# The experts of a two-layer kernel: fp32 products in place of three products of halves

## The chip, the cores and the metric

One Trainium2 chip, one of its NeuronCores. The metric is the device time of one execution in microseconds (us). Engines: PE is TensorE, PEld its weight load, DVE VectorE, ACT ScalarE, POOL GpSimd, SP the sync engine that issues most DMAs.

## The reference, cut to what matters

`x` is [2, 4096, 256]. Layer 0 is attention gated by a feed-forward net, layer 1 a selective scan gated by a mixture of experts. The change is in the mixture and in how its weights reach it:

```python
def _L1_ffn_ref(hidden_states, gate_w, Wg, Wu, Wd, Ws_g, Ws_u, Ws_d):
    ...
    logits = jnp.einsum('bsd,ed->bse', hidden_states, gate_w)
    scores = jax.nn.softmax(logits, axis=-1).transpose(0, 2, 1)
    topk_w, topk_idx = jax.lax.top_k(scores, cap)
    ...
    g = jnp.einsum('becd,efd->becf', x_tok, Wg)
    u = jnp.einsum('becd,efd->becf', x_tok, Wu)
    h = jax.nn.gelu(g, approximate=False) * u
    eo = jnp.einsum('becf,edf->becd', h, Wd) * topk_w[..., None]
    ...
    shared = jnp.einsum('bsf,fd->bsd', jax.nn.gelu(gs, approximate=False) * us, Ws_d)
    return out + shared
x = L0_attn_x
...
x = x + s * g
```

There are 16 experts of 512 tokens per batch row (`cap` is 512), and one shared expert that sees all 8192 tokens. All of it is float32.

## The kernel before, in words

Layer 0 runs per batch row: the feed-forward net, then attention over 32 tiles of 128 queries. Layer 1 is one long interleaved program.

**Two threads, one order.** `layer1_steps` (L2812) writes each engine's program from two generators: the scan (`scan_order`, L1359) and the experts (`moe_order`). One step of the scan is followed by one step of the experts (`pace.rate` is 1.0, and 1.3 only for a part of the choice of tokens), on every engine alike. So the order is written out by hand, every engine runs it in order, and semaphores do the waiting.

**The scan** goes in 512 *pairs* of states, two steps each: POOL multiplies a 128x1024 drive (L1596), ACT makes two decays of 128x512 (L1846), DVE scans two states (L1508), PE broadcasts the pair's C rows into a bank (`c_pair`, L1683), DVE multiplies (`scan_ch`, L1515), PE adds up eight 128x128 transposes (L1694). DVE's L1515 waits for `c_pair`, and the next `c_pair` waits for L1515.

**The experts** go in 48 *blocks* of 512 tokens: 16 of the shared expert, then, after the choice of tokens, 32 routed ones (16 experts, 2 batch rows). `pipeline` (L1928) starts a block every 19 steps, and a block takes 48, so two or three overlap. The tables at L1918 to L1923 say at which step of a block PE does what, and the other engines follow a step or more behind:

```python
TURN_AT = (7, 8)
LOGITS_AT = 13
GATE_AT = (17, 18, 19, 20)
UP_AT = (29, 31, 33, 35)
DOWN_AT = (40, 41, 43, 44)
FETCH_AT = (0, 4, 19)
```

*Turn* transposes 512x256 tokens in two banks (L2500). *Gate* and *up* make four 128x512 *fills* each (L2538 to L2540), *down* four of 128x256 (L2549 to L2551); shared blocks also make the logits (L2516 to L2518). All fills of both threads share two PSUM banks (`Fills`), so a fill waits until the fill two before it has been read out.

**Halves.** The kernel keeps every operand of these products as two tiles of type `float32r` (F32R in the code), `hi` a converted copy and `lo` what is left of the fp32 value, and each product is three matmuls: hi·hi, hi·lo, lo·hi. The halves are made as follows. For tokens: ACT copies the turned bank to `xt_hi` (L2160), DVE subtracts it for `xt_lo` (L2365). For hidden values: ACT copies the gate bank to `g` and applies Gelu (L2183, L2188), DVE multiplies by the up bank (L2381), ACT copies to `h_hi` (`upper`, L2194), POOL subtracts for `h_lo` (`lower`, L2286). For the weights of the gate: POOL. For the 51 matrices of the experts: during layer 0's attention, a matrix per tile, SP loads it, POOL splits it in two halves of 512 columns (L936, L938) and SP writes both to DRAM (`split_load`, `split_save`); layer 1 fetches both, `hi` and `lo` in rings of four (`fetch`, `wait_expert_slot`).

POOL also gathers the routed tokens (L2328) and scatter-adds the results (L2338) by indirect DMA.

Of the kernel before, what the change touches and what calls it, by code (L numbers as in the profile page):

```python
# [14 lines left out]
P = 128  # L15
# [669 lines left out]
class Attention(Stage):  # L685
# [4 lines left out]
    def __init__(self, nc, ctx, sems):  # L690
# [58 lines left out]
WEIGHTS = 3 * (EXPERTS + 1)  # L749
# [57 lines left out]
def attention_sync(e, w, k, ffn, b, a, g_dram, x1_dram, xn_dram, w_dram):  # L807
    x_dram = a["x"]

    def split_load(r):  # L810
        w.wait_ge(k.s_split, 4 * (r - 1))
        view = raw_weight(a, r)
        e.dma_start(k.w_raw[r % 2][:, :].rearrange("p (c n) -> p c n", c=view.shape[1]), view).then_inc(k.s_w_raw[r % 2], 16)

    def split_save(r):
        w.wait_ge(k.s_split, 4 * (r + 1))
        e.dma_start(w_dram[0][r], f32(k.w_hi[r % 2][:, :])).then_inc(k.s_w_saved[r % 2], 16)
        e.dma_start(w_dram[1][r], f32(k.w_lo[r % 2][:, :])).then_inc(k.s_w_saved[r % 2], 16)
# [112 lines left out]
def attention_gpsimd(e, w, k, consts, b):  # L931
    def split(r, half):
        raw, hi, lo = (t[r % 2][:, half * BANK:(half + 1) * BANK] for t in (k.w_raw, k.w_hi, k.w_lo))
        w.wait_ge(k.s_w_raw[r % 2], 16 * (r // 2 + 1))
        w.wait_ge(k.s_w_saved[r % 2], 32 * (r // 2))
        e.tensor_scalar(hi, raw, 1.0, 0.0, ALU.mult, ALU.add).then_inc(k.s_split, 1)  # L936
        w.wait_ge(k.s_split, 4 * r + 2 * half + 1)
        e.tensor_tensor(lo, raw, f32(hi), ALU.subtract).then_inc(k.s_split, 1)  # L938

    def residual(t):  # L940
        acc, x, n = k.acc[t % 2], k.x[t % 2], t // 2
        yield
        for half in range(2 if t < WEIGHTS else 0):
            split(t, half)
# [978 lines left out]
FETCH_AT = (0, 4, 19)  # L1923
# [19 lines left out]
class Experts(Stage):  # L1943
    def __init__(self, nc, ctx, sems):
# [6 lines left out]
        with ExitStack() as blocks:  # L1951
            room = Stage(nc, blocks, sems, "blocks")
            self.xt_hi = room.ring("moe_xt_hi", 2, [P, DC, CAPACITY], F32R)
            self.xt_lo = room.ring("moe_xt_lo", 2, [P, DC, CAPACITY], F32R)
            self.h_hi = room.sb("moe_h_hi", [P, HB, CAPACITY], F32R)
            self.h_lo = room.sb("moe_h_lo", [P, HB, CAPACITY], F32R)
# [24 lines left out]
        self.s_h_hi = self.sem("h_hi")  # L1981
        self.s_h_lo = self.sem("h_lo")
# [31 lines left out]
    def ws(self, kind):  # L2014
        return [t[kind][:, :].rearrange("p (c n) -> p c n", c=BLOCKS_OF[kind]) for t in (self.ws_hi, self.ws_lo)]

    def expert_w(self, r):

        return [t[r % 4][:, :].rearrange("p (c n) -> p c n", c=BLOCKS_OF[r % 3]) for t in (self.w_hi, self.w_lo)]
# [31 lines left out]
def moe_sync(e, w, k, fills, a, pace, xn_dram, acc_dram, list_dram, w_dram, last):  # L2051
# [5 lines left out]
    def prepare():  # L2057
        e.dma_start(k.gate_raw[:, :, :], a["gateT"].rearrange("(c p) n -> p c n", p=P)).then_inc(k.s_gate_raw, 16)
        load(0)
        for kind in range(3):  # L2060
            for half, slot in enumerate((k.ws_hi[kind], k.ws_lo[kind])):
                e.dma_start(f32(slot[:, :]), w_dram[half][3 * EXPERTS + kind]).then_inc(k.s_ws[kind], 16)
            yield
# [27 lines left out]
    def fetch(r):  # L2091
# [5 lines left out]
        for half, slot in enumerate((k.w_hi[r % 4], k.w_lo[r % 4])):  # L2097
            e.dma_start(f32(slot[:, :]), w_dram[half][r]).then_inc(k.s_w[r % 4], 16)
# [10 lines left out]
def moe_landings(k):  # L2109
# [4 lines left out]
        (sem, 32) for sem in k.s_ws] + [(sem, 32 * 3 * EXPERTS // 4) for sem in k.s_w]  # L2114
# [856 lines left out]
```

## Time and profile before

| | us |
|---|---|
| runs (3) | 4620.27, 4620.67, 4626.92; median 4620.67 |
| profiled execution | 4625.5, its span 4623.7 |
| layer 0 | 0 to about 2000 |
| layer 1, shared blocks | about 2040 to 2650 |
| choice of tokens | about 2650 to 3020 |
| routed blocks | about 3020 to 4480 |
| last of the scan, combine | to 4624 |

Busy shares over the span: PE 86%, DVE 76%, POOL 56%, ACT 55%. A share is an average over stages with different limits, so the prediction reads each stage by itself. A matmul's record is longer than the time until the next one can start; how fast PE goes is read from the starts.

### The profile page before, as it was taken

The page shows a single profiled execution, that of the slowest core. Times are in us where ns is not written, and L with a number is a line of the kernel's source. Part 1 is how long each engine was busy: PE and PEld are TensorE (multiplying, and loading weights), DVE is VectorE, ACT ScalarE, POOL GpSimd, SP SyncE. Part 2 cuts the span into 40 slices and gives each one's busy share as a digit, 9 for nine tenths or more (in the row PEclk, how much of TensorE's full clock was granted, in tenths as well). Part 3 has the DMA queues.
Part 4 walks back from the last instruction along what each step waited for, and adds up shares of the span by engine and source line. Part 5 has one row for each costly group of instructions (what it writes and reads, how often), then busy time and mean ns, then how long its engine had stood idle before and what let it go on. Part 6 is the DMA issues. An engine that isn't in the chain of part 4 may idle for free. (4 is left out here: it accounts for less than half of the span.)

```text
span 4623.7 us, 68001 instructions
## 1 busy us (share of the span) xinstructions
PE 3964.4 (86%) x24660; PEld 3384.1 (73%) x24660; DVE 3508.3 (76%) x4975; ACT 2557.7 (55%) x4869; POOL 2586.6 (56%) x1858
## 2 busy tenths in 40 slices
PE   8899999969999999888888767688888888888864
PEld 7798999957899899667777646566676666666653
DVE  5467676745666766448898889888898888988887
ACT  6544444446444444467666643266666666676654
POOL 3122222232122200147666638788899998999887
PEclk9999999989999999889999858799999999999997
DMA  2022222221222210234444321355666566656558
GB/s 85 26 101 92 91 84 83 92 83 35 78 86 86 91 33 24 68 101 151 137 153 138 125 82 66 117 185 160 186 189 182 173 183 190 174 180 176 180 177 314
DMA packets 271490, 572.90 MB, mean 124 GB/s; under 512 B 37169, under 2 KB 157746, under 8 KB 271154
## 3 DMA queue, kind: packets, MB, share of 16 engines
q1 hardware_dynamic: 246578, 534.98, 34.8%
q0 software_dynamic: 24576, 33.57, 4.0%
q8 instruction: 195, 3.19, 0.3%
q14 instruction: 141, 1.16, 0.1%
HBM read 445.64 MB, written 122.81 MB: 123 GB/s over the span
## 5 line engine op out<-in xcount | busy, mean ns | idle before, releaser
L1596 POOL TENSOR_TENSOR scan_drive_sb<-scan_b_wide_sb,scan_du_sb 128x1024 f32<-128x1024 f32 x512 | 1299.4, 2565 | 267.7 <-DVE scan_h_sb L1508 256.5
L1508 DVE TENSOR_TENSOR_SCAN scan_h_sb<-decay_bank,scan_state_sb,scan_drive_sb 128x512 f32<-128x512 f32 x896 | 1116.8, 1269 | 115.5 <-ACT decay_bank L1846 109.9
L1846 ACT ACTIVATE decay_bank<-scan_delta_sb,a_neg_sb 128x512 f32<-128x512 f32 x1024 | 701.1, 687 | 380.2 <-DVE scan_h_sb L1508 375.8
L1515 DVE TENSOR_TENSOR scan_ch_sb<-c_pair,scan_h_sb 128x1024 f32<-128x1024 f32 x512 | 614.7, 1200 | 56.4 <-PE c_pair L1683 54.4
L1694 PE MATMUL y_bank<-identity_sb,scan_ch_sb 128*128 128x128 f32 x4096 | 641.0, 288 | 5.6 <-ACT scan_temp_sb L1864 5.1
L1013 PE MATMUL ybank<-v_low_hi_lo_sb,pt_hi_b_sb 128*128 128x384 f32 x2048 | 625.8, 342 | 11.6 <-DVE pt_lo_b_sb L885 11.1
L1694 PEld LDWEIGHTS y_bank<-identity_sb,scan_ch_sb 128*128 128x128 f32 x4096 | 536.7, 150 | 117.3 <-issue 16.7
L1683 PE MATMUL c_pair<-scan_cc_sb,select_state_sb 128*128 128x512 f32 x1024 | 382.8, 457 | 271.8 <-DVE scan_ch_sb L1515 269.6
L1050 ACT ACTIVATE p_b_sb<-scores,softmax_cols_b_sb 128x1024 f32<-128x1024 f32 x256 | 285.6, 1115 | 559.8 <-DVE softmax_cols_b_sb L879 414.8
L1014 PE MATMUL ybank<-v_low_hi_lo_sb,pt_lo_b_sb 128*128 128x256 f32 x2048 | 575.5, 281 | 0.0
L885 DVE TENSOR_TENSOR pt_lo_b_sb<-pt,pt_hi_b_sb 128x512 fp32r<-128x512 f32 x512 | 350.1, 689 | 176.7 <-ACT pt_hi_b_sb L1059 175.5
L1059 ACT ACTIVATE pt_hi_b_sb<-pt 128x512 fp32r<-128x512 f32 x512 | 303.9, 595 | 269.7 <-PE pt L1001 269.1
L1683 PEld LDWEIGHTS c_pair<-scan_cc_sb,select_state_sb 128*128 128x128 f32 x1024 | 176.3, 205 | 351.7 <-DVE scan_ch_sb L1515 336.0
L1013 PEld LDWEIGHTS ybank<-v_low_hi_lo_sb,pt_hi_b_sb 128*128 128x128 f32 x2048 | 386.3, 189 | 31.7 <-DVE pt_lo_b_sb L885 20.5
L1014 PEld LDWEIGHTS ybank<-v_low_hi_lo_sb,pt_lo_b_sb 128*128 128x128 f32 x2048 | 387.7, 189 | 10.0
L948 POOL TENSOR_TENSOR acc_b_sb<-acc_b_sb,g_in_b_sb 128x256 f32<-128x256 f32 x64 | 47.2, 737 | 533.7 <-DVE acc_b_sb L921 533.7
L2286 POOL TENSOR_TENSOR moe_h_lo_sb<-moe_g_sb,moe_h_hi_sb 128x512 fp32r<-128x512 f32 x192 | 284.7, 1483 | 84.4 <-ACT moe_h_hi_sb L2194 84.3
L873 DVE TENSOR_REDUCE softmax_cols_b_sb<-scores 128x1 f32<-128x1024 f32 x256 | 311.0, 1215 | 9.9 <-PE scores L979 9.9
L1001 PE MATMUL pt<-identity_sb,p_b_sb 128*128 128x128 f32 x2048 | 305.9, 272 | 0.8 <-ACT p_b_sb L1050 0.8
L1001 PEld LDWEIGHTS pt<-identity_sb,p_b_sb 128*128 128x128 f32 x2048 | 250.0, 140 | 40.3 <-ACT p_b_sb L1050 1.7
L936 POOL TENSOR_SCALAR split_hi_sb<-split_raw_sb 128x512 fp32r<-128x512 f32 x102 | 63.1, 619 | 381.5 <-DMA split_raw_sb<-WdT 120.0
L2538 PE MATMUL layer_bank<-moe_xt_hi_sb,expert_hi_sb 128*128 128x512 f32 x512 | 226.7, 443 | 33.6 <-DVE moe_xt_lo_sb L2365 14.9
(328 smaller groups left out, 9940.8 us busy)
## 6 DMA issues: line engine op xcount, KB each, us to landing
scan_b_wide_sb<-b_scratch SPq DMA_DIRECT2D x512, 512.0 KB
w_hi_scratch<-split_hi_sb SPq DMA_DIRECT2D x51, 512.0 KB, 2.8
w_lo_scratch<-split_lo_sb SPq DMA_DIRECT2D x51, 512.0 KB, 4.1
expert_hi_sb<-w_hi_scratch SPq DMA_DIRECT2D x48, 512.0 KB
expert_lo_sb<-w_lo_scratch SPq DMA_DIRECT2D x48, 512.0 KB
x_b_sb<-x SPq DMA_DIRECT2D x16, 512.0 KB, 4.0
split_raw_sb<-WgT SPq DMA_DIRECT2D x16, 512.0 KB, 5.4
x_res_b_sb<-x SPq DMA_DIRECT2D x64, 128.0 KB, 4.9
```

The source lines that it names most:

```text
L873: e.tensor_reduce(v[:, 0, c:c + 1], k.scores[i % 2][:, :], AX_X, ALU.max, negate=True).then_inc(k.s_chunk_max, 1)
L885: e.tensor_tensor(k.pt_lo[n % 2][:, :], k.pt[n % 2][:, :], f32(k.pt_hi[n % 2][:, :]), ALU.subtract).then_inc(k.s_pt_lo, 1)
L1001: turned = e.transpose(k.pt[n % 2][:, j * P:(j + 1) * P], k.p[i % 2][:, kb * P:(kb + 1) * P], consts.identity[:, :])
L1013: e.matmul(k.y_bank[:, 0:D + P], k.pt_hi[n % 2][:, cols], kv.v[:, block, :], start=(kb == 0), stop=False, skip_group_check=True)
L1014: last = e.matmul(k.y_bank[:, 0:D], k.pt_lo[n % 2][:, cols], kv.v[:, block, 0:D], start=False, stop=(kb == KEY_BLOCKS - 1), skip_group_che ...
L1059: e.activation(k.pt_hi[n % 2][:, :], k.pt[n % 2][:, :], ACT.Copy).then_inc(k.s_pt_hi, 1)
L1508: e.tensor_tensor_scan(k.h[i % H_BUFFERS][:, j, :], k.decay_banks[S % DECAY_BANKS][:, :], k.drive[i % DRIVE_BUFFERS][:, j, :], start, ALU. ...
L1515: e.tensor_tensor(k.ch[i % CH_BUFFERS][:, :, :], k.c_bank[:, :, :], k.h[i % H_BUFFERS][:, :, :], ALU.mult).then_inc(k.s_ch, 1)
L1596: e.tensor_tensor(k.drive[i % DRIVE_BUFFERS][:, :, :], k.b_wide[i % B_BUFFERS][:, :, :], k.du[c % 2][:, :].unsqueeze(1).broadcast_to([P, P ...
L1683: last = e.matmul(k.c_bank[:, j, :], wt.select[:, n:n + 1].broadcast_to([P, P]), k.cc[c % 2][:, :], start=True, stop=True)
L1694: last = e.matmul(k.y_bank[:, tokens], k.ch[i % CH_BUFFERS][:, j, tokens], consts.identity[:, :], start=(n == 0 and t == 0), stop=(n == ST ...
L1846: e.activation(k.decay_banks[S % DECAY_BANKS][:, :], k.delta[c % 2][:, :], ACT.Exp, scale=wt.a[:, n:n + 1]).then_inc(k.s_decay, 1)
```

## The change

Every product of the experts and of the gate becomes one fp32 matmul per 128 rows of contraction, on operands that are not split. `xt`, `h` and the weights are one fp32 tile each. DVE's product goes from the up bank and `g` straight into `h`, of which there are now two. The steps `turn` on DVE, `upper` on ACT and `lower` on POOL, the splitting in layer 0 and its scratch in DRAM are gone. Expert weights are fetched raw, in a ring of six.

```diff
@@ attention_sync, attention_gpsimd (layer 0)
-    def split_load(r):
-        w.wait_ge(k.s_split, 4 * (r - 1))
...
-        e.dma_start(w_dram[0][r], f32(k.w_hi[r % 2][:, :])).then_inc(k.s_w_saved[r % 2], 16)
-        e.dma_start(w_dram[1][r], f32(k.w_lo[r % 2][:, :])).then_inc(k.s_w_saved[r % 2], 16)
...
-        e.tensor_scalar(hi, raw, 1.0, 0.0, ALU.mult, ALU.add).then_inc(k.s_split, 1)
-        w.wait_ge(k.s_split, 4 * r + 2 * half + 1)
-        e.tensor_tensor(lo, raw, f32(hi), ALU.subtract).then_inc(k.s_split, 1)
@@ tables
-FETCH_AT = (0, 4, 19)
+FETCH_AT = (0, 4, 8)
+W_SLOTS = 6
@@ Experts
+            self.xt = room.ring("moe_xt", 2, [P, DC, CAPACITY])
+            self.h = room.ring("moe_h", 2, [P, HB, CAPACITY])
...
+                self.w = room.ring("expert", W_SLOTS, [P, 1024])
@@ moe_sync: fetch, wait_expert_slot
-        for half, slot in enumerate((k.w_hi[r % 4], k.w_lo[r % 4])):
-            e.dma_start(f32(slot[:, :]), w_dram[half][r]).then_inc(k.s_w[r % 4], 16)
+        e.dma_start(k.expert_w(r), raw_weight(a, r)).then_inc(k.s_w[r % W_SLOTS], 16)
...
+    freed_by = (wait_gate, wait_up, wait_down)[kind]
+    freed_by(w, fills, ALL_GROUPS + 2 * (expert - W_SLOTS // 3) + 1)
@@ moe_scalar
-        e.activation(k.xt_hi[q % 2][:, c, :], fills.bank("moe_turned", q, c), ACT.Copy).then_inc(k.s_xt_hi, 1)
+        e.activation(k.xt[q % 2][:, c, :], fills.bank("moe_turned", q, c), ACT.Copy).then_inc(fills.emptied("moe_turned", q, c), 1)
...
-        w.wait_ge(k.s_h_lo, HB * (q - 1) + f + 1)
+        if q > 0:
+            fills.wait_emptied(w, "moe_up", q - 1, f)
...
-    def upper(q, f):
...
-        e.activation(k.h_hi[:, f, :], k.g[f][:, :], ACT.Copy).then_inc(k.s_h_hi, 1)
@@ moe_gpsimd
-    def lower(q, f):
...
-        e.tensor_tensor(k.h_lo[:, f, :], k.g[f][:, :], f32(k.h_hi[:, f, :]), ALU.subtract).then_inc(k.s_h_lo, 1)
@@ moe_vector
-    def turn(q, c):
...
-        e.tensor_tensor(k.xt_lo[q % 2][:, c, :], fills.bank("moe_turned", q, c), f32(k.xt_hi[q % 2][:, c, :]),
-                        ALU.subtract).then_inc(fills.emptied("moe_turned", q, c), 1)
...
+        if q > 1:
+            wait_down(w, fills, q - 2)
+        e.tensor_tensor(k.h[q % 2][:, f, :], fills.bank("moe_up", q, f), k.g[f][:, :], ALU.mult).then_inc(fills.emptied("moe_up", q, f), 1)
@@ moe_tensor: logits, up (gate and up fills), down
+                last = e.matmul(out, k.xt[q % 2][:, c, rows], k.gate_raw[:, c, :], start=(c == 0), stop=(c == DC - 1))
...
-            e.matmul(bank, hi[:, c, cols], xt_hi[:, c, :], start=(c == 0), stop=False)
-            e.matmul(bank, hi[:, c, cols], xt_lo[:, c, :], start=False, stop=False)
-            last = e.matmul(bank, lo[:, c, cols], xt_hi[:, c, :], start=False, stop=(c == DC - 1))
+            last = e.matmul(bank, weight[:, c, cols], k.xt[q % 2][:, c, :], start=(c == 0), stop=(c == DC - 1))
...
+        wait_hidden(w, fills, q)
...
+            last = e.matmul(out, k.h[q % 2][:, f, rows], weight[:, f, :], start=(f == 0), stop=(f == HB - 1))
```

On PE, at the gate steps of a routed block, two fills stand between two broadcasts of C. Before:

```order
L1683 MATMUL c_pair<-scan_cc_sb,select_state_sb 128x512 x2
L1694 MATMUL y_bank<-identity_sb,scan_ch_sb 128x128 x4
L2538 MATMUL layer_bank<-moe_xt_hi_sb,expert_hi_sb 128x512
L2539 MATMUL layer_bank<-moe_xt_lo_sb,expert_hi_sb 128x512
L2540 MATMUL layer_bank<-moe_xt_hi_sb,expert_lo_sb 128x512
L2538 MATMUL layer_bank<-moe_xt_hi_sb,expert_hi_sb 128x512
L2539 MATMUL layer_bank<-moe_xt_lo_sb,expert_hi_sb 128x512
L2540 MATMUL layer_bank<-moe_xt_hi_sb,expert_lo_sb 128x512
L1694 MATMUL y_bank<-identity_sb,scan_ch_sb 128x128 x4
```

The six rows in the middle are one fill; a second one follows. Now:

```order
L1647 MATMUL c_pair<-scan_cc_sb,select_state_sb 128x512 x2
L1658 MATMUL y_bank<-identity_sb,scan_ch_sb 128x128 x4
L2454 MATMUL layer_bank<-moe_xt_sb,expert_sb 128x512 x2
L1658 MATMUL y_bank<-identity_sb,scan_ch_sb 128x128 x4
L2454 MATMUL layer_bank<-moe_xt_sb,expert_sb 128x512 x2
L1647 MATMUL c_pair<-scan_cc_sb,select_state_sb 128x512 x2
```

The six matmuls of a fill are two fp32 ones; nothing else has moved past them.

On DVE, at the turn and the first up steps of a routed block, before:

```order
L1508 SCALAR_TENSOR_TENSOR scan_h_sb<-decay_bank,scan_state_sb,scan_drive_sb 128x512
L2365 TENSOR_TENSOR moe_xt_lo_sb<-layer_bank,moe_xt_hi_sb 128x512
L1508 SCALAR_TENSOR_TENSOR scan_h_sb<-decay_bank,scan_state_sb,scan_drive_sb 128x512
L1515 TENSOR_TENSOR scan_ch_sb<-c_pair,scan_h_sb 128x1024
L2365 TENSOR_TENSOR moe_xt_lo_sb<-layer_bank,moe_xt_hi_sb 128x512
L1508 SCALAR_TENSOR_TENSOR scan_h_sb<-decay_bank,scan_state_sb,scan_drive_sb 128x512
L2381 TENSOR_TENSOR moe_g_sb<-layer_bank,moe_g_sb 128x512
```

Now:

```order
L1472 SCALAR_TENSOR_TENSOR scan_h_sb<-decay_bank,scan_state_sb,scan_drive_sb 128x512 x2
L1479 TENSOR_TENSOR scan_ch_sb<-c_pair,scan_h_sb 128x1024
L1472 SCALAR_TENSOR_TENSOR scan_h_sb<-decay_bank,scan_state_sb,scan_drive_sb 128x512
L2303 TENSOR_TENSOR moe_h_sb<-layer_bank,moe_g_sb 128x512
```

The two subtractions between the scans are gone; the product stands where it stood and writes another tile.

## Rows read from the trace of the kernel before

**Rows 1.** The page: busy us, share of the span, instructions; PE's granted clock in tenths.
```profile
PE 3964.4 (86%) x24660; PEld 3384.1 (73%) x24660; DVE 3508.3 (76%) x4975; ACT 2557.7 (55%) x4869; POOL 2586.6 (56%) x1858
...
PEclk9999999989999999889999858799999999999997
```

**Rows 2.** Windows, busy us: stretch, length, PE, PEld, DVE, ACT, POOL; clock, DMA, GB/s.
```profile
1400.00:1600.00 200.00, 199.80 (x1231) 180.70 (x1230) 139.84 (x300) 87.97 (x174) 50.63 (x68) 1.00 0.25 86
1700.00:1900.00 200.00, 197.44 (x1233) 179.84 (x1231) 136.53 (x299) 86.93 (x173) 19.54 (x34) 1.00 0.07 22
2080.00:2600.00 520.00, 459.85 (x2712) 382.75 (x2711) 442.33 (x458) 356.41 (x763) 347.06 (x192) 0.94 0.44 142
3100.00:4400.00 1300.00, 1081.20 (x6250) 880.04 (x6248) 1128.28 (x1124) 867.10 (x1608) 1188.65 (x729) 0.97 0.60 180
```

**Rows 3.** Windows of DVE's L1515 alone, one per pair: stretch, length, busy (count).
```profile
2080.00:2600.00 520.00, 128.63 (x107) 0.94 0.44 142
3100.00:4400.00 1300.00, 326.90 (x273) 0.97 0.60 180
4526.00:4580.00 54.00, 18.94 (x16) 0.85 0.82 291
```

**Rows 4.** Waits, routed stretch 3100 to 4400: us in total, times, longest.
```profile
PE c_pair L1683 <- DVE scan_ch_sb L1515: 102.8, 98, 3.7
DVE scan_h_sb L1508 <- ACT decay_bank L1846: 75.4, 30, 5.3
ACT moe_h_hi_sb L2194 <- DVE moe_g_sb L2381: 63.8, 52, 5.5
POOL scan_drive_sb L1596 <- DVE scan_h_sb L1508: 15.2, 19, 3.0
```

**Rows 5.** Waits, shared stretch 2080 to 2600.
```profile
POOL scan_drive_sb L1596 <- DVE scan_h_sb L1508: 128.5, 74, 8.3
...
DVE scan_h_sb L1508 <- ACT decay_bank L1846: 25.1, 11, 3.8
```

**Rows 6.** PE's timeline, 3152 to 3170: start us, length; the next start ends each.
```profile
3152.35 0.39 PE L2538 MATMUL layer_bank<-moe_xt_hi_sb,expert_hi_sb 128*128 128x512 f32 x1
...
3153.73 0.60 PE L1694 MATMUL y_bank<-identity_sb,scan_ch_sb 128*128 128x128 f32 x4
...
3157.86 0.28 PE L2549 MATMUL layer_bank<-expert_hi_sb,moe_h_hi_sb 128*128 128x256 f32 x1
...
3159.29 0.60 PE L1694 MATMUL y_bank<-identity_sb,scan_ch_sb 128*128 128x128 f32 x4
...
3166.59 2.74 PE L1642 MATMUL layer_bank<-scan_left_sb,conv_taps_sb 128*128 128x512 f32 x6
3169.17 0.60 PE L1694 MATMUL y_bank<-identity_sb,scan_ch_sb 128*128 128x128 f32 x4
```

**Rows 7.** PE's timeline at 35 us: eight fp32 matmuls 256 columns wide.
```profile
35.13 3.62 PE L376 MATMUL ffn_bank<-w2T_raw_sb,ones_sb 128*128 128x256 f32 x16
38.40 0.58 PE L614 MATMUL ffn_bank<-xt_hi_b_sb,sign_sb 128*128 128x512 f32 x1
```

**Rows 8.** The chain that ended last, 4041 to 4480: shares by line.
```profile
by line: issue 17.6%; POOL scan_drive_sb L1596 12.0%; DVE scan_h_sb L1508 11.4%; DVE scan_ch_sb L1515 4.7%; PE y_bank L1694 4.6%; POOL moe_scratch L2338 4.3%; PE layer_bank L2538 4.1%; PE layer_bank L2540 3.9%; PE layer_bank L2539 3.8%; PE 
```

**Rows 9.** Groups in layer 1, 2000 to the end: busy us, mean ns; idle before, releaser.
```profile
L2194 ACT ACTIVATE moe_h_hi_sb<-moe_g_sb 128x512 fp32r<-128x512 f32 x184 | 114.9, 624 | 104.0 <-DVE moe_g_sb L2381 104.0
L2365 DVE TENSOR_TENSOR moe_xt_lo_sb<-layer_bank,moe_xt_hi_sb 128x512 fp32r<-128x512 f32 x90 | 60.8, 675 | 18.6 <-ACT moe_xt_hi_sb L2160 18.6
```

**Rows 10.** POOL's groups in the routed stretch 3100 to 4400.
```profile
L1596 POOL TENSOR_TENSOR scan_drive_sb<-scan_b_wide_sb,scan_du_sb 128x1024 f32<-128x1024 f32 x273 | 720.1, 2680 | 16.8 <-DVE scan_h_sb L1508 15.2
L2286 POOL TENSOR_TENSOR moe_h_lo_sb<-moe_g_sb,moe_h_hi_sb 128x512 fp32r<-128x512 f32 x114 | 180.1, 1580 | 1.7 <-ACT moe_h_hi_sb L2194 1.6
```

**Rows 11.** PE's timeline in a shared block: three of the 24 matmuls of the logits.
```profile
2099.76 0.26 PE L2516 MATMUL layer_bank<-gate_hi_sb,moe_xt_hi_sb 128*128 128x16 f32 x1
2099.87 0.26 PE L2517 MATMUL layer_bank<-gate_lo_sb,moe_xt_hi_sb 128*128 128x16 f32 x1
2099.98 0.26 PE L2518 MATMUL layer_bank<-gate_hi_sb,moe_xt_lo_sb 128*128 128x16 f32 x1
```

**Rows 12.** One line of attention on PE, twice four tiles, first with the splitting, then without.
```profile
L1025 PE MATMUL misc<-identity_sb,acc_b_sb x10: 270/271/273, 1393.1 to 1488.0; 128*128 128x128 f32 x10
L1025 PE MATMUL misc<-identity_sb,acc_b_sb x10: 270/271/273, 1678.3 to 1773.1; 128*128 128x128 f32 x10
```

More of the change, by code:

```diff
@@ L2048, in turns, with moe_sync @@
     return flat(t).rearrange("p (m k) -> p m k", k=TURNS)[:, :, half * GT:(half + 1) * GT]
-def moe_sync(e, w, k, fills, a, pace, xn_dram, acc_dram, list_dram, w_dram, last):
+def moe_sync(e, w, k, fills, a, pace, xn_dram, acc_dram, list_dram, last):
     def load(q):
@@ L2132, in wait_down, with wait_hidden @@
         fills.wait_filled(w, "moe_down", q, j)
+def wait_hidden(w, fills, q):
+    for f in (HB - 2, HB - 1):
+        fills.wait_emptied(w, "moe_up", q, f)
 def wait_lists(w, fills):
@@ L2252, in block @@
                 gelus(q)
-        if h is not None:
-            upper(q, h)
     def shared(q, s):
@@ L2339, in scatter @@
                              k.out[pair][:, j % 2, :], None, compute_op=ALU.add).then_inc(k.s_scatter[pair], 16)
-    def shared(q, s):
-        if q == 0 and s == LOGITS_AT - 2:
-            gate_weights()
-        h = part(UP_AT, s - 3)
-        if h is not None:
-            lower(q, h)
     def routed(q, s):
-        h, j = part(UP_AT, s - 3), part(DOWN_AT, s - 3)
+        j = part(DOWN_AT, s - 3)
         if s < SLOT_TILES:
             gather(q - ALL_GROUPS, s)
-        if h is not None:
-            lower(q, h)
         if j is not None:
             scatter(q, j)
-    yield from moe_order(pace, prepare_steps(), shared, choose(), routed, last)
+    yield from moe_order(pace, prepare_steps(), nothing, choose(), routed, last)
 def moe_vector(e, w, k, fills, consts, pace, last):
-    def turn(q, c):
-        w.wait_ge(k.s_xt_hi, DC * q + c + 1)
-        if q > 1:
-            wait_up(w, fills, q - 2)
-        e.tensor_tensor(k.xt_lo[q % 2][:, c, :], fills.bank("moe_turned", q, c), f32(k.xt_hi[q % 2][:, c, :]),
-                        ALU.subtract).then_inc(fills.emptied("moe_turned", q, c), 1)
     def gate_max(q):
@@ L2474, in block @@
     def block(q, s):
-        c, f = part(TURN_AT, s - 2), part(UP_AT, s - 1)
-        if c is not None:
-            turn(q, c)
+        f = part(UP_AT, s - 1)
         if f is not None:
@@ L2515, in logits @@
             for c in range(DC):
-                e.matmul(out, xt_hi[:, c, rows], k.gate_hi[:, c, :], start=(c == 0), stop=False)
-                e.matmul(out, xt_hi[:, c, rows], k.gate_lo[:, c, :], start=False, stop=False)
-                last = e.matmul(out, xt_lo[:, c, rows], k.gate_hi[:, c, :], start=False, stop=(c == DC - 1))
+                last = e.matmul(out, k.xt[q % 2][:, c, rows], k.gate_raw[:, c, :], start=(c == 0), stop=(c == DC - 1))
         last.then_inc(fills.filled("logits", q), 1)
@@ L2532, in up @@
         wait_turned(q)
-        hi, lo = weights(q, kind)
-        xt_hi, xt_lo = k.xt_hi[q % 2], k.xt_lo[q % 2]
+        weight = weights(q, kind)
         cols = slice(f * P, (f + 1) * P)
@@ L2548, in down @@
         for f in range(HB):
-            e.matmul(out, k.h_hi[:, f, rows], hi[:, f, :], start=(f == 0), stop=False)
-            e.matmul(out, k.h_hi[:, f, rows], lo[:, f, :], start=False, stop=False)
-            last = e.matmul(out, k.h_lo[:, f, rows], hi[:, f, :], start=False, stop=(f == HB - 1))
+            last = e.matmul(out, k.h[q % 2][:, f, rows], weight[:, f, :], start=(f == 0), stop=(f == HB - 1))
         last.then_inc(fills.filled("moe_down", q, j), 1)
@@ L2832, in two_layers @@
     list_dram = scratch("list_scratch", [2, LISTS, CAPACITY])
-    w_dram = [scratch(f"w_{half}_scratch", [WEIGHTS, P, 1024]) for half in ("hi", "lo")]
     with ExitStack() as ctx:
```

91 lines of the change are left out of this document (16 added, 75 removed).

## The prediction

> **What bounds the kernel now.** I read the page first, for where PE stays busy and how its clock stands [rows 1], then the windows, stage by stage [rows 2]. The change touches layer 1, whose pace is that of the scan: 512 pairs, two steps each, so its time is the time of a pair, and the windows of DVE's L1515 count the pairs [rows 3]. The shared stretch goes at 520/107 = 4.86 us a pair, the routed one at 1300/273 = 4.76, and the last pairs, without experts, at 54/16 = 3.4. So the experts' work costs some 1.4 us a pair, and a block of 19 steps (9.5 pairs) takes 46.2 us among the shared and 45.2 us among the routed.
>
> Who sets these 1.4 us? In the routed stretch POOL is busy 1188.65/1300 = 91%, DVE 87%, PE 83%, ACT 67% [rows 2]. By that POOL would be the bound, and its drive multiplications wait for DVE only 15.2 us there [rows 4]. But in the shared stretch POOL is busy only 67%, waits 128.5 us [rows 2, 5], and a pair takes no less. The reader is to see there that taking work from POOL alone does not buy its whole time: PE and DVE are close behind. The chain that ended last says the same. Of its stretch among the routed blocks, POOL's drive and scatter hold 12.0 + 4.3%, the gate and up fills on PE 11.8%, DVE's two scan lines 16.1% [rows 8]. No engine holds it alone; the engines hand it on.
>
> **PE, added.** A gate or up fill is six matmuls, from 3152.35 to 3153.73, 1.38 us. As fp32 it is two products 512 wide. The convolution of the scan shows three such, as six records (each fp32 matmul leaves two), from 3166.59 to 3169.17: 0.86 us each [rows 6], so 1.72 a fill, 0.34 more. A down fill is twelve matmuls, from 3157.86 to 3159.29, 1.43 us [rows 6]; now it is four fp32 products 256 wide, of which eight took 38.40 − 35.13 = 3.27 us [rows 7]: 4 × 0.41 = 1.64, 0.21 more. A block has eight and four: 8 × 0.34 + 4 × 0.21 = 3.56 us, of which the gates are 1.36; over 48 blocks 171 us. How much of it is on the path? At the gate steps two fills stand between two broadcasts of C, with no step between: 2 × 1.38 for the fills, and with the broadcast and the adding up the pair is already longer than the bare 3.4. I count the gates in full, 48 × 1.36 = **+65**. The chain bears this out: 11.8% of 439 us is 52 us, times 0.34/1.38 it is 13 us on 9.7 blocks, 1.3 a block. Ups come every second step, downs while ACT is busy with Gelu; PE waits for L1515 102.8 us of the 1300 [rows 4], 3.6 us a block, and can use them. Of the remaining 2.2 us a block, 106 us in all, I count a quarter, **+26**; the bounds are 0 and 106.
>
> The Trainium skill, page "FP8 and Floating Point Precision", section "TensorE Precision Notes", speaks against the change more strongly: true fp32 takes four passes through the array. By that rule, as an estimate, four thirds of the three matmuls now would be 1.84 us a fill and 1.91 a down fill, 5.6 us a block, and the sum below would end at about 4615. The rows of fp32 products in this very trace are cheaper than four thirds, and the sum goes by them.
>
> **PE, removed.** The logits of a shared block are 24 matmuls, 0.11 us from start to start [rows 11]; now eight, of two records each. Nothing in the trace is fp32 of that shape; between the same 0.11 a record (16 × 0.11, 0.9 us less a block) and no gain, I take half: 16 × 0.45 = **−7**.
>
> **DVE, removed.** `turn` goes: 96 subtractions of 0.675 us [rows 9], 65 us. They stand at the turn steps, where PE has four transposes and no fill, so there DVE's own order is the limit, and the subtraction sits between the scans. I count all, **−65**. Below this stands 18.6 us more that DVE waited for ACT's copy just before them; above it, half, where ACT or POOL is late anyway. The product stays as it is; its new wait, for the down fills of two blocks before, ended some 20 steps earlier.
>
> **POOL, removed.** `lower` goes: 192 subtractions. In the shared blocks POOL waits for DVE anyway [rows 5], so these are worth nothing there. In the routed ones 128 × 1.58 = 202 us [rows 10]. By the shared stretch's pace they are worth 0, by POOL's 91% the whole 202; the named share of POOL in the chain, 16% with the scatter, is nearer the low end. I take a quarter, **−51**. What is late next, where POOL's part goes, is DVE's scan and PE's fills.
>
> **ACT, removed.** `upper` goes: 192 copies of 0.624 us, and the waits for DVE's product in front of them, 63.8 us in 1300 [rows 4, 9]. ACT runs in order, so a decay behind such a wait is late too. DVE waits 75.4 + 25.1 us for decays in 1820 us [rows 4, 5], though Gelu with its four passes stays and is the larger part of it. Between 0 and 50 I take **−15**.
>
> **Layer 0.** The splitting goes from POOL and 153 DMAs from SP. Four tiles of attention take 1488.0 − 1393.1 = 94.9 us with it and 94.8 without [rows 12]; PE is busy 199.80 of 200 us there [rows 2]. **−1**.
>
> **DMAs of layer 1.** 51 fetches of 512 KB in place of 102. The third fetch of an expert moves from step 19 to step 8, past the loads of some five drives in SP's queue. With six slots each fetch waits for a use of two experts before, at least 21 steps back, so nothing behind it stands still. The weights land 9 steps or more before use, 21 us. Worth 0; if the cover were gone, a late fetch would stop PE and be seen as a wait for a DMA.
>
> **The sum.** 65 + 26 − 7 − 65 − 51 − 15 − 1 = −48. The profiled execution took 4625.5 us, so 4577.5; the median of the runs shown stands 4.8 below that execution, so I forecast **4573 us**. Per block this is about −1.3 us among the routed (43.9, or 4.62 a pair) and −0.2 among the shared.
>
> **The rivals.**
> (a) *PE becomes the bound, slower.* PE's 83% plus 3.56/45.2 = 8% makes 91%. Once the waits for L1515 are used up, each fill delays the next broadcast of C, and DVE waits for `c_pair`. Then half of the 106 us counts, and what DVE and POOL give up is half hidden: 65 + 53 − 33 − 25 − 7 − 1 = +52, 4673 us. For it: the shared stretch, where POOL waits and PE is busy 88%, is as slow as the routed one. Against it: the 102.8 us that PE waits for DVE. It decides where PE is busy over some 90%.
> (b) *POOL was the bound, a larger gain.* Then two thirds of the 202 us count, and 30 us for ACT: 65 + 26 − 7 − 65 − 135 − 30 − 1 = −147, 4474 us. For it: 91% and 15.2 us of waiting. Against it: the shared stretch.
> (c) *It comes out even.* The routed pace is held by PE and DVE as the shared one is, POOL and ACT give 20 us between them, and the rest cancels: 65 + 26 − 7 − 65 − 20 − 1 = −2, 4619 us.
>
> **How the numbers follow.** Forecast 0.53, (a) 0.21, (b) 0.13, (c) 0.13. The range is 4510 to 4660: it holds the forecast with a POOL share of up to half, and the near parts of (a) and (b), leaving about 0.1 on each side. Faster and slower mean by over 0.2%, 9 us, about what a measurement of this kernel can tell from no change: faster 0.66, same 0.13, slower 0.21.
>
> **What would show it.** Right: fills of 1.72 us; L1515 at about 4.6 us a pair among the routed blocks and at 4.8 among the shared; POOL below 80% there, with its drives waiting for DVE; layer 0 as before. Wrong: PE over 90% busy in both stretches with DVE waiting for `c_pair` (a); a routed pair under 4.45 us (b); fp32 fills of 1.84 us or more, or PE waiting for a weight's DMA.

## The result and the profile after

| | kernel before | changed kernel | ratio (95% interval) |
|---|---|---|---|
| first comparison, median us | 4620.47 (4 runs) | 4578.51 (4 runs) | 0.9912 (0.9895 to 0.993) |
| once more, median us | 4624.48 (13 runs) | 4589.46 (6 runs) | 0.9916 (0.9901 to 0.9931) |

The changed kernel is faster by some 0.9%, 40 us. The forecast was 4573 us, 48 us less. The profiled execution after has a span of 4577.4 us. Its page, the lines that answer to [rows 1]:

```profile
PE 4081.2 (89%) x22996; PEld 3207.4 (70%) x22996; DVE 3432.3 (75%) x4879; ACT 2449.2 (54%) x4677; POOL 2149.6 (47%) x1460
...
PEclk9999999989999999899999858799999999999985
```

PE is busier by 117 us and POOL less so by 437. The windows of the shared and the routed stretch (columns as in [rows 2]; the routed window lies 20 us earlier than the one of before, as the scan stands 29 to 45 us further):

```profile
2080.00:2600.00 520.00, 482.08 (x2267) 333.86 (x2266) 440.46 (x445) 333.54 (x724) 301.68 (x155) 0.96 0.45 142
3080.00:4380.00 1300.00, 1170.19 (x5353) 789.84 (x5352) 1108.64 (x1076) 811.84 (x1512) 1057.31 (x620) 0.98 0.57 164
```

POOL's share among the routed blocks falls from 91% to 81%, PE's rises from 83% to 90% [rows 2]. The windows of DVE's scan product alone, now L1479, which answer to [rows 3]:

```profile
2080.00:2600.00 520.00, 132.34 (x110) 0.96 0.45 142
3080.00:4380.00 1300.00, 331.90 (x276) 0.98 0.57 164
```

A pair takes 520/110 = 4.73 us among the shared blocks (4.86 before) and 1300/276 = 4.71 among the routed (4.76). The forecast was 4.8 and 4.6: the two stages have changed places. From one start of this line to the next, worked out from the starts of L1515 and L1479 in the two timelines, the stages take (us):

| stage | before | after | difference |
|---|---|---|---|
| to the first pair (layer 0, first steps) | 2038.3 | 2021.2 | -17.1 |
| shared, pairs 0 to 105 | 505.3 | 492.0 | -13.3 |
| choice of tokens, pairs 105 to 173 | 452.7 | 453.9 | +1.3 |
| routed, pairs 173 to 480 | 1457.1 | 1440.9 | -16.2 |
| rest, to the end of the span | 170.4 | 169.3 | -1.1 |

More than a third of the gain lies ahead of the first pair, where the forecast had 1 us for layer 0. (In the kernel before, layer 0 ends at 1908 us and not at about 2000; the start of the scan and the logits of four blocks stand between it and the first pair.) In the routed blocks the pair's mean time by the step of the block at which it starts (counted from the first turn on PE as step 7, two steps a pair) moves where the change put its hands:

```
step              7     9    11    13    15    17    19    21    23    25
before         5.17  4.87  4.61  4.47  4.18  4.12  5.13  6.16  4.27  4.59
after          4.29  4.83  4.45  4.48  4.24  4.45  5.97  5.60  4.48  4.04
```

The turns (step 7) gain 0.88 us, the gates (17 and 19) lose 0.33 + 0.84, and the pairs at 21 and 25 gain 0.56 and 0.55. Waits of the changed kernel among the routed blocks, 3080 to 4380, which answer to [rows 4]:

```profile
POOL scan_drive_sb L1560 <- DVE scan_h_sb L1472: 104.4, 77, 3.7
DVE scan_h_sb L1472 <- ACT decay_bank L1810: 75.3, 33, 4.1
PE c_pair L1647 <- DVE scan_ch_sb L1479: 73.1, 72, 4.8
DVE scan_ch_sb L1479 <- PE c_pair L1647: 62.4, 57, 3.8
```

POOL's drives, which waited 15.2 us for DVE, now wait 104.4: what POOL no longer computes it waits. PE's wait for DVE shrank from 102.8 to 73.1. The chain that ended last, 3990 to 4420, answers to [rows 8]:

```profile
by line: PE layer_bank L2454 20.2%; issue 11.9%; DVE scan_h_sb L1472 10.3%; PE y_bank L1658 7.2%; DVE scan_ch_sb L1479 5.9%; POOL scan_drive_sb L1560 5.1%; PE c_pair L1647 5.0%; ACT moe_g_sb L2144 3.5%; PE layer_bank L2463 2.7%; POOL moe_sc
```

The gate and up fills (L2454) hold 20.2% of it, where their three lines held 11.8%; POOL's drive has gone from 12.0 to 5.1%.

### The profile page after: what moved, and what is told of

Same layout as the page of the kernel before. It is cut to its first block and busy times, and to the rows that moved or that the text cites. A ratio compares the mean times of both kernels' runs of the same rounds, so it can differ in the third digit from the quotient of the medians.

```text
span 4577.4 us, 63600 instructions
## 1 busy us (share of the span) xinstructions
PE 4081.2 (89%) x22996; PEld 3207.4 (70%) x22996; DVE 3432.3 (75%) x4879; ACT 2449.2 (54%) x4677; POOL 2149.6 (47%) x1460
## 5 line engine op out<-in xcount | busy, mean ns | idle before, releaser
L1560 POOL TENSOR_TENSOR scan_drive_sb<-scan_b_wide_sb,scan_du_sb 128x1024 f32<-128x1024 f32 x512 | 1270.4, 2517 | 458.4 <-DVE scan_h_sb L1472 431.4
L1479 DVE TENSOR_TENSOR scan_ch_sb<-c_pair,scan_h_sb 128x1024 f32<-128x1024 f32 x512 | 615.2, 1202 | 97.6 <-PE c_pair L1647 97.3
L1647 PE MATMUL c_pair<-scan_cc_sb,select_state_sb 128*128 128x512 f32 x1024 | 441.6, 515 | 206.7 <-DVE scan_ch_sb L1479 205.3
L2454 PE MATMUL layer_bank<-moe_xt_sb,expert_sb 128*128 128x512 f32 x1024 | 494.4, 606 | 17.2 <-DVE moe_h_sb L2303 13.5
L2454 PEld LDWEIGHTS layer_bank<-moe_xt_sb,expert_sb 128*128 128x128 f32 x1024 | 180.2, 195 | 150.1 <-issue 130.5
L2463 PE MATMUL layer_bank<-expert_sb,moe_h_sb 128*128 128x256 f32 x1024 | 250.5, 388 | 30.2 <-ACT moe_out_sb L2192 20.9
```

What stands on the lines that cost most here:

```text
L1479: e.tensor_tensor(k.ch[i % CH_BUFFERS][:, :, :], k.c_bank[:, :, :], k.h[i % H_BUFFERS][:, :, :], ALU.mult).then_inc(k.s_ch, 1)
L1560: e.tensor_tensor(k.drive[i % DRIVE_BUFFERS][:, :, :], k.b_wide[i % B_BUFFERS][:, :, :], k.du[c % 2][:, :].unsqueeze(1).broadcast_to([P, P ...
L1647: last = e.matmul(k.c_bank[:, j, :], wt.select[:, n:n + 1].broadcast_to([P, P]), k.cc[c % 2][:, :], start=True, stop=True)
L2454: last = e.matmul(bank, weight[:, c, cols], k.xt[q % 2][:, c, :], start=(c == 0), stop=(c == DC - 1))
```

## The experiments

Twelve kernels ran. One is the changed kernel again, one puts back three terms of the prediction's sum together, two move the fills, and each of the others puts back or takes away one term. A price below is the difference of two ratios to the kernel before, times 4622 us; the changed kernel stands at 0.9914, the mean of its two ratios. With intervals of about 0.0013 on each, a price is known to some 8 us. The changed kernel ran again beside three of the others only (the splitting, POOL's and DVE's subtraction put back); the rest are compared with it through the kernel before, which ran beside every one. Expectations that give prices of earlier runs reckon from the second ratio alone, 0.9916.

**The changed kernel again**, as the base.

> The changed kernel once more, beside the other runs of this set, as the base of their differences. Both theories: about 42 us under the kernel before (0.991), of which the scan's first pair already stands 15 to 20 us earlier.

0.9916 (0.9901 to 0.9931): as expected; the first pair stood at 2021.6.

**The splitting in layer 0 put back.** The halves go to DRAM, and nothing reads them.

```diff
+    def split(r, half):
...
+        for half in range(2 if t < WEIGHTS else 0):
+            split(t, half)
```

> The changed kernel with the splitting of the weights in layer 0 put back (POOL's two passes per half, SP's three DMAs per matrix); nothing reads the halves. The prediction's term for it was 1 us. Theory A, from the two traces (layer 0's last tile starts 18.7 us earlier in the changed kernel; between the batch rows PE waits 23.9 us for DVE's L514 before and 15.5 after): the splitting is not hidden, above all at the end of a batch row, and costs 13 to 20 us here. Theory B: layer 0 differs by chance of the execution (its clock or its DMAs), and this kernel takes as long as the changed one within 4 us.

0.9944 (0.9932 to 0.9956): 14 us. Theory A; the splitting was not hidden. Where it shows is PE's wait between the two batch rows. First before, then the changed kernel, then this one:

```profile
PE ffn_bank L601 <- DVE x_b_sb L514: 24.1, 2, 23.9
```
```profile
PE ffn_bank L601 <- DVE x_b_sb L514: 15.8, 2, 15.5
```
```profile
PE ffn_bank L601 <- DVE x_b_sb L514: 25.1, 2, 24.9
```

Nine of the 14 us are this one wait. The rest lies in tiles within the rows: from the start of the first tile of attention to that of the last, by L1025 and L989, layer 0 takes 1681.0 us before, 1664.9 in the changed kernel and 1678.0 here, and 5 of these 13 us are tiles that are a few tenths of a microsecond longer (the section on the hardware shows why). Why PE waits at the end of a row is read from POOL and SP in the kernel before, at the last tile of a batch row (start, length; SPq is SP's DMA queue):

```profile
950.13 0.79 SPq L813 DMA_DIRECT2D split_raw_sb<-WuT  x1
...
955.63 0.62 POOL L936 TENSOR_SCALAR split_hi_sb<-split_raw_sb 128x512 fp32r<-128x512 f32 x1 [7.37 <-DMA split_raw_sb<-WuT]
956.33 1.26 POOL L938 TENSOR_TENSOR split_lo_sb<-split_raw_sb,split_hi_sb 128x512 fp32r<-128x512 f32 x1
957.55 0.62 POOL L936 TENSOR_SCALAR split_hi_sb<-split_raw_sb 128x512 fp32r<-128x512 f32 x1
958.26 1.26 POOL L938 TENSOR_TENSOR split_lo_sb<-split_raw_sb,split_hi_sb 128x512 fp32r<-128x512 f32 x1
959.48 0.72 POOL L948 TENSOR_TENSOR acc_b_sb<-acc_b_sb,g_in_b_sb 128x256 f32<-128x256 f32 x1
...
963.55 0.43 SPq L817 DMA_DIRECT2D w_hi_scratch<-split_hi_sb  x1
964.03 0.45 SPq L818 DMA_DIRECT2D w_lo_scratch<-split_lo_sb  x1
967.83 13.79 SPq L480 DMA_DIRECT2D x_b_sb<-x  x4
```

POOL waits 7.4 us for a weight and splits it for 3.9 before it may finish the tile (L948), SP waits for that and for the split, and only then loads the next batch row (L480). Inside a row this is hidden, since PE has the next tile; at the row's end PE has nothing.

**POOL's subtraction put back.**

```diff
+    def lower(q, f):
+        fills.wait_emptied(w, "moe_up", q, f)
+        h = k.h[q % 2][:, f, :]
...
+        e.tensor_tensor(k.spare[f % 2][:, :], h, h, ALU.subtract).then_inc(k.s_spare, 1)
```

> The changed kernel with a subtraction of 128x512 on POOL put back where the subtraction for h_lo stood (two steps behind each product, in all 48 blocks); it writes a tile that nobody reads, and nobody waits for it soon. The prediction: 51 us more (a quarter of its 202 us of busy time in the routed blocks), none of it in the shared ones. Rival, POOL is the bound when it has this work: 100 to 140 us more. Rival, POOL is hidden: under 10 us.

0.992 (0.9906 to 0.9933): 3 us, within the uncertainty. POOL is hidden. Windows and waits of POOL in this kernel, 3080 to 4380:

```profile
3080.00:4380.00 1300.00, 1167.87 (x5297) 788.16 (x5296) 1101.57 (x1069) 803.09 (x1498) 1157.99 (x730) 0.97 0.56 162
```
```profile
POOL scan_drive_sb L1560 <- DVE scan_h_sb L1472: 26.0, 22, 3.2
```
```profile
L2230 POOL TENSOR_TENSOR moe_spare_sb<-moe_h_sb 128x512 fp32r<-128x512 f32 x115 | 153.9, 1338 | 0.0
```

POOL is 89% busy again, its drives wait 26.0 us in place of 104.4, and the kernel takes as long. The subtraction put back takes 1.34 us, a little less than the 1.58 of the one removed [rows 10].

**The same from the other side: POOL's subtraction left out of the kernel before**, but for the first block.

```diff
-        if h is not None:
+        if h is not None and q == 0:
             lower(q, h)
...
-        w.wait_ge(k.s_h_lo, HB * (q + 1))
+        w.wait_ge(k.s_h_lo, HB)
+        w.wait_ge(k.s_h_hi, HB * (q + 1))
```

> The kernel before with POOL's subtraction for h_lo left out of every block but the first; the down products then read the h_lo of block 0, so their values are others, and Gelu's copy waits for ACT's copy in its place. The prediction's term: 51 us less than before. Theory A, from the run that put it back into the changed kernel (2 us): POOL's subtraction was hidden before as well, 0 to 8 us less. Theory B, POOL mattered only together with DVE's subtraction and ACT's copy, which the changed kernel no longer has: 15 to 50 us less.

0.9987 (0.9977 to 0.9996): 6 us. Theory A. Its waits, 3080 to 4380:

```profile
POOL scan_drive_sb L1596 <- DVE scan_h_sb L1508: 124.5, 87, 3.3
```

15.2 us of waiting before have become 124.5. An engine that was busy 91% of its time gave back 6 us for the some 200 us of work that it lost in the routed blocks [rows 10]. One thing stands beside this: PE's granted clock in the routed stretch of this execution was 0.95, against 0.97 before [rows 2], which can have taken a part of a gain. In the run that put the subtraction back, the clock was the lower one with it (0.97 against 0.98 without), and it still cost only 3 us.

**DVE's subtraction at the turns put back.**

```diff
+    def turn(q, c):
+        w.wait_ge(k.s_spare, DC * q + c + 1)
...
+        e.tensor_tensor(k.spare[c][:, :], fills.bank("moe_turned", q, c), k.xt[q % 2][:, c, :],
+                        ALU.subtract).then_inc(fills.emptied("moe_turned", q, c), 1)
```

> The changed kernel with DVE's subtraction of 128x512 at the two turn steps put back, the bank given free by it as before; its result is not read. The prediction: 65 us more, seen as pairs at steps 7 to 10 longer by about 1.3 us a block together. Rival, half hidden because PE or ACT is late there anyway: 33 us.

1.0036 (1.0023 to 1.0048): 56 us, near the 65 of the prediction and far from 33. The routed pair at step 7 takes 5.41 us in place of 4.29, and the one at step 25 about 4.5 in place of 4.04. This term alone is larger than the whole gain.

**ACT's copy put back.**

```diff
+    def upper(q, f):
+        fills.wait_emptied(w, "moe_up", q, f)
...
+        e.activation(k.spare[f % 2][:, :], k.h[q % 2][:, f, :], ACT.Copy).then_inc(k.s_spare, 1)
```

> The changed kernel with ACT's copy of 128x512 put back where the copy for h_hi stood (a step behind each product, in all 48 blocks), with its wait for the product; its result is not read. The prediction: 15 us more, from decays that wait behind it. Bounds 0 and 50.

0.9925 (0.9911 to 0.9938): 5 us, in the lower part of the bounds.

**All three put back at once**, PE left in fp32 and layer 0 without splitting.

> The changed kernel with all three put back: DVE's subtraction at the turns, ACT's copy and POOL's subtraction behind the products; PE stays in fp32, layer 0 without splitting. If the single prices add up (55, 5 and 2 us in the runs before), 62 us more than the changed kernel. If they hold each other up, 75 to 130 us more; the prediction's terms make 131.

1.0053 (1.0041 to 1.0066): 64 us; the single prices make 56 + 5 + 3 = 64. They add up within the uncertainty, so no sign is left that one of the three was held up by another.

**The gate fills as six float32r matmuls.**

```diff
+            if kind == 0:
...
+                e.matmul(bank, left, right, start=(c == 0), stop=False)
+                e.matmul(bank, left, right, start=False, stop=False)
+                last = e.matmul(bank, left, right, start=False, stop=(c == DC - 1))
```

> The changed kernel with the gate fills alone as six float32r matmuls, as before (1.38 us a fill). Those six read the tokens once rounded and a weight of the scan in place of the expert's, so the values of the gates are others. The prediction counted the longer gate fills in full: 65 us less than the changed kernel. Rival, the Gelu and the decays behind it hold the pairs at steps 19 to 22, not the fills: 0 to 25 us less.

0.9808 (0.9794 to 0.9821): 49 us less. The gates' longer fills are on the path, three quarters of what a full count gives (65), and not the Gelu alone. In the routed blocks the pairs at steps 17, 19 and 21 take 4.03, 5.52 and 5.49 us where the changed kernel has 4.45, 5.97 and 5.60.

**The up and down fills as float32r matmuls.** The same edit for the ups, and twelve matmuls for a down.

> The changed kernel with the up and down fills alone as float32r matmuls, six and twelve a fill as before; the down fills and the up fills read a weight of the scan in place of the expert's, so their values are others. The prediction: 26 us less than the changed kernel (a quarter of 106). Rival, PE is the bound: 53 to 106 us less. Rival, they use PE's waits: 0 to 10.

0.9878 (0.9863 to 0.9894): 17 us less, between the prediction's quarter and the rival's 0 to 10; with 8 us of uncertainty neither is clearly excluded, but PE as the bound (53 to 106) is.

**The logits as 24 float32r matmuls.**

```diff
-                last = e.matmul(out, k.xt[q % 2][:, c, rows], k.gate_raw[:, c, :], start=(c == 0), stop=(c == DC - 1))
+                left, right = k.xt[q % 2][:, c, rows], k.gate_r[:, c, :]
+                e.matmul(out, left, right, start=(c == 0), stop=False)
+                e.matmul(out, left, right, start=False, stop=False)
+                last = e.matmul(out, left, right, start=False, stop=(c == DC - 1))
```

> The changed kernel with the logits alone as 24 float32r matmuls, as before, on tokens and gate weights rounded once, so the choice of tokens can differ. The prediction's term: 7 us more. From the traces' pairs at step 13 of the shared blocks (5.52 us before, 4.71 in the changed kernel): up to 13 us more. Rival, hidden: 0.

0.9985 (0.9973 to 0.9998): 33 us, above every expectation. In the profiled execution pair 105 starts 23 us later than in the changed kernel (2536.6 and 2513.2); the stretch from the first pair to it takes 511.5 us in place of 492.0, and the shared pairs at steps 11 and 13 take 5.42 and 5.94 in place of 4.80 and 4.71. The logits' own time explains 16 us: 2.68 us a block in place of 1.71, 16 × 0.97, a quarter of it ahead of the first pair. The rest of the 23 can be PE's clock. Windows of the shared stage, PE alone (stretch, length, busy, granted clock, DMA, GB/s), first before, then the changed kernel, then this one:

```profile
2038.31:2543.63 505.32, 447.31 (x2643) 0.94 0.45 144
```
```profile
2021.24:2513.22 491.98, 462.64 (x2203) 0.97 0.46 148
```
```profile
2025.09:2536.57 511.48, 483.32 (x2291) 0.95 0.44 143
```

0.02 of 511 us at full speed is some 10 us, an estimate from these rows. The section on the hardware shows that the clock falls in the logits and just behind them. The 10 us by which 33 exceeds 23 are little more than the uncertainty of a price, and no trace shows where they would lie.

**The fills spread out.** Does the pair at the gates pay for two fills between two broadcasts?

```diff
-TURN_AT = (7, 8)
+TURN_AT = (8, 9)
-GATE_AT = (17, 18, 19, 20)
+GATE_AT = (15, 17, 19, 21)
-DOWN_AT = (40, 41, 43, 44)
+DOWN_AT = (41, 42, 44, 45)
```

> The changed kernel with its fills spread out: a gate fill every second step (15, 17, 19, 21 in place of 17 to 20), the turns and the downs one step later each. If the pairs at the gate steps are long because two fills of 1.72 us stand between two broadcasts of C (6.0 and 5.6 us in the trace against about 4.4 elsewhere), a block gets shorter by 0.5 to 1.5 us: 24 to 70 us less. If they are long because ACT is shut for some 5 us by Gelu, whatever PE does: within 15 us of the changed kernel.

0.9834 (0.982 to 0.9847): 4541.92 us, 37 less than the changed kernel, and the fastest of the kernels that compute the same values. Its windows of L1479:

```profile
2080.00:2600.00 520.00, 135.79 (x113) 0.98 0.46 147
3080.00:4380.00 1300.00, 339.42 (x284) 0.98 0.58 166
```

1300/284 = 4.58 us a routed pair. PE waits for DVE only 44.0 us there, and DVE for PE 45.8 (62.4):

```profile
DVE scan_ch_sb L1479 <- PE c_pair L1647: 45.8, 37, 5.3
PE c_pair L1647 <- DVE scan_ch_sb L1479: 44.0, 51, 3.1
```

So the same matmuls cost less in this order, and the pairs at the gates were not long because of Gelu alone. Three tables moved at once, though; the spread gates alone did not run, so what part of the 37 us is theirs is not shown.

**The downs later still**, behind Gelu: gates as above, turns at 7 and 8, downs at 43, 44, 46, 47.

> The changed kernel with the gate fills every second step (15, 17, 19, 21), the turns where they were, and the down fills two steps later still (43, 44, 46, 47), so that no fill but the last gate falls on the 5 us that ACT is shut by Gelu. The earlier spread gave 37 us less than the changed kernel, with its pair at Gelu at 6.0 us. If fills that wait there for ACT hold that pair, another 10 to 20 us less (47 to 57 in all); if Gelu holds the scan through the decays alone, the same 37 within 8.

0.9915 (0.9902 to 0.9927): no gain on the changed kernel. Neither expectation held. Counted from the first turn of a routed block, its eighth pair got shorter (5.32 us against 6.04 with the first spread), but the tenth, the first and the second longer: 4.78, 5.24 and 4.95 against 3.89, 4.98 and 4.52. Downs, turns and downs of two blocks now follow each other there without a step between them. So spread gates do not pay in every order: the same gates gave 37 us in one order and nothing in the other. That fills cost more where they stand close fits both runs, but was not tested by itself.

## Why the prediction was right, and where it was not

The forecast of 48 us less was near the 40 measured, and the range and the sign held. Its terms were not as good as its sum, and that the sum came so near was luck:

| term | prediction | measured by |
|---|---|---|
| gate fills | +65 | +49, gates as halves |
| ups and downs | +26 | +17, ups and downs as halves |
| logits | -7 | -33, logits as halves |
| DVE's subtraction | -65 | -56, put back |
| POOL's subtraction | -51 | -3 put back, -6 left out of before |
| ACT's copy | -15 | -5, put back |
| layer 0 | -1 | -14, splitting put back |
| sum | -48 | -45 (with -3 for POOL) |

The measured prices add up to -45, and the two comparisons give -40, which lies within their uncertainty; what the list leaves out (the raw fetches of layer 1, the second `h`) is therefore no more than some 20 us, but no run prices it. The forecast came out because wrong terms cancelled: POOL was counted 48 us too high, and the logits and layer 0 together 39 too low. The place was wrong as well: a block was to gain 1.3 us among the routed and 0.2 among the shared, and the pairs give 0.5 (9.5 × 0.05) and 1.2 (9.5 × 0.13). Of its signs for being right, the fills of 1.72 us came and POOL's drives waited for DVE; a routed pair of 4.6 us, POOL below 80% (it is at 81%) and layer 0 as before did not.

PE's granted clock over the whole execution rose from 0.935 to 0.943. It is no rival to the prices of layer 0 and of the three put-backs: the kernel with the splitting has 0.942, and the one with all three has 0.947 and takes 64 us more.

- **PE, added: right in mechanism, somewhat too large.** A fill is as long as forecast. From PE's timeline of the changed kernel, a down and a gate fill, each up to the start of the next row:

```profile
3142.16 1.89 PE L2463 MATMUL layer_bank<-expert_sb,moe_h_sb 128*128 128x256 f32 x8
3143.89 0.60 PE L1658 MATMUL y_bank<-identity_sb,scan_ch_sb 128*128 128x128 f32 x4
...
3148.14 1.88 PE L2454 MATMUL layer_bank<-moe_xt_sb,expert_sb 128*128 128x512 f32 x4
3149.86 0.60 PE L1658 MATMUL y_bank<-identity_sb,scan_ch_sb 128*128 128x128 f32 x4
```

  1.72 us for the gate as forecast, 1.73 for the down where 1.64 was. By the four passes of the Trainium skill, page "FP8 and Floating Point Precision", section "TensorE Precision Notes", and with a half's matmul taken as one pass, they would be, as an estimate, 1.84 and 1.91 us; the rows decide for less. An fp32 product 512 wide takes 0.86 us, 3.7 times the 0.23 (1.38/6) of a matmul of halves.
- **DVE, removed: right.** Of 65 us 56 are real.
- **POOL, removed: the step that failed.** It took a quarter of 202 us, from 91% busy and from 16% of the chain. Two runs give 3 and 6 us. When POOL's work went, its drives waited for DVE in its place (15.2 us became 104.4, and 124.5 in the other run). So the chain's share was no price; that it named POOL because the engines hand the work on to each other is the likely reading, and is not shown. The prediction had the sign for this in hand, POOL's idle time among the shared blocks at the same pace, and did not follow it to the end.
- **PE, removed: the logits were mis-sized.** Half of 0.9 us a block was taken; the whole is real (1.71 us in place of 2.68, 16 us), and the clock falls less often at the shorter run, which no term stood for. Of the 33 us measured a trace shows 23.
- **Layer 0: a step that failed.** Four tiles are 94.9 and 94.8 us with and without the splitting [rows 12], which is true of those tiles. The end of a batch row, where the splitting has no cover, was not looked at; it costs 9 us. Some other tiles are longer by up to half a microsecond, 5 us in all (below), and none of them is among the four of rows 12.
- **ACT, removed:** 5 us of 15, within its bounds.
- **Not explained:** the routed pair at step 21, 6.16 us before and 5.60 after, is at 5.76 with all three put back and no shorter by much (5.49) with the gates as halves. What made it shorter no run shows.
- **The rivals.** (b), POOL as the bound, falls with the two runs on its subtraction. (a) is half true: PE is busy 93% and 90% in the two stretches, DVE waits longer for `c_pair` (62.4 us, where the same stretch of before has 35.9), and PE's fills lead the chain, as it said. But its fills cost 49 + 17 us where it counted 65 + 53, and DVE's subtraction and the logits give more than it granted, so the end is not slower. (c) falls with the ratio. The wait of before, 3080 to 4380:

```profile
DVE scan_ch_sb L1515 <- PE c_pair L1683: 35.9, 25, 3.2
```

## What to carry to other kernels

A busy share, or a share of the chain, is not a price: test whether the engine's freed time turns into a wait for the one beside it. When work is hidden beside a loop, look at the loop's last pass, where nothing hides it. Equal amounts of PE work cost more or less by their order: moving nine entries of three tables gave 37 us, nearly as much as the whole change, and another order gave nothing. A sum of terms that comes out near the measured time does not show that the terms are right; put each back alone.

## What the runs showed of the hardware that was not expected

**POOL's splitting stops a small instruction on DVE.** In layer 0's attention DVE takes the smaller of two columns of 128x1 (L879 before, L853 after). Minimum, median and longest in ns, before, after, and with the splitting put back:

```profile
L879 DVE TENSOR_TENSOR softmax_cols_b_sb<-softmax_cols_b_sb x192: 159/159/1184, 187.7 to 1891.1; 128x1 f32<-128x1 f32 x192
```
```profile
L853 DVE TENSOR_TENSOR softmax_cols_b_sb<-softmax_cols_b_sb x192: 158/159/163, 185.1 to 1872.4; 128x1 f32<-128x1 f32 x192
```
```profile
L879 DVE TENSOR_TENSOR softmax_cols_b_sb<-softmax_cols_b_sb x192: 159/159/1282, 183.6 to 1883.6; 128x1 f32<-128x1 f32 x192
```

The longest one of before, beside POOL's splitting:

```profile
651.20 0.62 POOL L936 TENSOR_SCALAR split_hi_sb<-split_raw_sb 128x512 fp32r<-128x512 f32 x1
651.90 1.29 POOL L938 TENSOR_TENSOR split_lo_sb<-split_raw_sb,split_hi_sb 128x512 fp32r<-128x512 f32 x1
652.02 1.18 DVE L879 TENSOR_TENSOR softmax_cols_b_sb<-softmax_cols_b_sb 128x1 f32<-128x1 f32 x1
```

It starts inside POOL's subtraction and ends with it, at 653.20 and 653.19. 39 of the 192 take over 300 ns before, none after: 21 start inside POOL's subtraction (L938) and 18 inside its conversion (L936), and each of the 39 ends within 0.02 us of the POOL instruction that it met. Those of about 1 us lie in tiles that are 0.3 to 0.5 us longer (by the starts of L1025 and L989, 23.70 us in place of 23.16 for the tile around 652). The Trainium skill, page "GPSIMD Engine Reference", section "1. Specifications", says that POOL shares its SBUF interfaces with VectorE, with contention for DVE instructions that read two inputs from SBUF. The trace agrees: DVE's instruction has two such inputs and takes up to 1.18 us in place of 0.159.

**PE's clock falls inside a run of narrow matmuls, or just behind it.** The timeline of the kernel before, in the logits of a shared block:

```profile
2049.02 0.26 PE L2516 MATMUL layer_bank<-gate_hi_sb,moe_xt_hi_sb 128*128 128x16 f32 x1
2049.13 0.26 PE L2517 MATMUL layer_bank<-gate_lo_sb,moe_xt_hi_sb 128*128 128x16 f32 x1
...
2050.30 0.36 PE L2518 MATMUL layer_bank<-gate_hi_sb,moe_xt_lo_sb 128*128 128x16 f32 x1
2050.52 0.36 PE L2516 MATMUL layer_bank<-gate_hi_sb,moe_xt_hi_sb 128*128 128x16 f32 x1
```

From 0.11 us a matmul they go to 0.21 within the run. Granted clock in the 9 us ahead, in the run, and behind it:

```profile
2040.00:2049.00 9.00, 6.75 (x38) 1.00 0.77 233
2049.00:2053.00 4.00, 4.00 (x27) 0.65 0.44 134
2053.00:2060.00 7.00, 6.88 (x29) 0.71 0.19 76
```

The clock goes from 2.4 to 1.2 GHz while PE issues 16-column matmuls without a gap, after 9 us in which it had waited a quarter of the time, and it is still low behind the run. Five of the 16 runs of the logits are stretched so before (2.99 to 5.11 us in place of 2.6 to 2.7), two after (2.24 and 3.41 in place of 1.71, all others within 0.1). The run of the first block, which is stretched in both, lies in a stretch ahead of the scan's first pair.

More often the clock falls just behind the run. One run with the logits put back, and the stretch behind it, then the same run of the changed kernel:

```profile
2314.16:2316.99 2.83, 2.83 (x28) 1.00 0.48 149
2316.99:2322.00 5.01, 5.01 (x18) 0.66 0.40 127
```
```profile
2299.07:2300.93 1.86, 1.86 (x20) 1.00 0.22 79
2300.93:2306.00 5.07, 5.07 (x22) 1.00 0.46 169
```

By the granted clock of the traces, in the 12 shared blocks that run beside the scan, the clock falls in the run of the logits or within 1.5 us of its end 10 times before, 9 times with the logits put back, and twice in the changed kernel. The last two kernels differ only in the logits and the rounding of what they read. Why the longer run of halves does this is not shown.
